# Warm-up matrix products of TensorE placed elsewhere in the first stage of a fused online-learning and SwiGLU kernel

### Which function is being tuned?

```python
# L0_attn_x: (16, 256, 128) float32; HIDDEN = 384
def step(W, inp):                       # one of 256 steps, 16 sequences at once
    xt, vt = inp
    y = xt @ W.T
    err = y - vt
    gW = scale * (err.T @ xt)
    return (W - eta * gW, y)
v = einsum('bsd,ed->bse', x, Wkv[d:, :]) + bkv[d:]
_, ys = scan(step, W0, (xs, vs))

x = x + layernorm(attn(layernorm(x), W0, Wkv, bkv, eta))
x = x + layernorm(ffn(layernorm(x), w_gate, w_up, w_down))
# ffn: h = silu(x @ wg.T) * (x @ wu.T); h @ wd.T, the weights int32 / 127
```

### Which lines change?

Eleven calls of the warm-up product stand ahead of the first transpose (four before), two behind it (six before), and one ahead of each of the first two squares of N (four and two before). Nothing else differs.

```diff
             pe.wait_ge(consts, 1)
-            keep_warm(4)
+            keep_warm(11)
             x_transposed(0)
-            keep_warm(6)
+            keep_warm(2)
             x_transposed(1)
             gram(0)
             setup(0)
             gram(1)
             setup(1)
-            keep_warm(4)
+            keep_warm(1)
             n_squared(0)
-            keep_warm(2)
+            keep_warm(1)
             n_squared(1)
             x_transposed(2)
             t_first(0)
```

### What did one profiled run look like?

One profiled execution on the slowest core, in us unless ns is written; L12 is line 12 of the kernel. 1 busy time (PEld: TensorE's weight loads), 2 busy tenths in 40 slices (PEclk: granted clock), 3 DMA queues, 4 the chain that ended last, 5 costly groups with the idle time before them and its releaser, 6 DMA issues.

```text
span 131.9 us, 3698 instructions
## 1 busy us (share of the span) xinstructions
PE 122.4 (93%) x1082; PEld 120.2 (91%) x1082; DVE 96.6 (73%) x378; ACT 99.0 (75%) x429; POOL 90.2 (68%) x200
## 2 busy tenths in 40 slices
PE   6199999999999999999999999999999999999950
PEld 5199899999999999999999999999999999878940
DVE  0748778988977997889877768776876869765540
ACT  3232978989998897988988998797988689785340
POOL 7666894894789958699788775665484944772270
PEclk9999999999999999999999999999999999999998
DMA  1337333300000000101000000101100010110102
GB/s 32 91 100 221 108 105 98 96 16 5 0 0 0 7 20 20 30 15 42 0 24 21 23 20 2 43 11 31 27 20 20 20 40 5 42 40 23 42 21 78
DMA packets 10242, 5.14 MB, mean 39 GB/s; under 512 B 880, under 2 KB 10224, under 8 KB 10224
## 3 DMA queue, kind: packets, MB, share of 16 engines
q1 hardware_dynamic: 10088, 4.85, 13.3%
q10 hardware_dynamic: 136, 0.07, 0.2%
HBM read 2.82 MB, written 2.10 MB: 37 GB/s over the span
## 4 chain that ended last, share of the span: by engine, by line
PE 85%; POOL 4%; ACT 2%; DMA 2%; DVE 2%; issue 1%; POOLq 0%
PE ps_down L1248 15%; PE ps_ffn L1235 8%; PE ps_ffn L1237 7%; PE ps_y L1205 5%; PE ps_y L1217 5%; PE ps_chain L1213 5%; PE ps_tgn L1265 5%; PE ps_tgn L1272 5%; PE ps_pq L1303 5%; PE ps_pq L1281 4%; PE ps_pq L1288 3%; PE ps_chain L1180 3%; PE ps_tgn L1259 3%; PE ps_pq L1295 3%; POOL rstd L313 3%; PE ps_ffn L1317 2%
## 5 line engine op out<-in xcount | busy, mean ns | idle before, releaser
L313 POOL TENSOR_TENSOR rstd<-meansq_eps,neg_half 128x2 f32<-128x2 f32 (+1 forms) x51 | 35.0, 687 | 4.0
L310 POOL TENSOR_TENSOR meansq_eps<-meansq,eps_col 128x2 f32<-128x2 f32 (+1 forms) x51 | 10.2, 200 | 25.2 <-ACT squares L446 25.1
L1248 PE MATMUL ps_down<-downT,h 128*128 128x128 f32 x180 | 24.2, 277 | 0.2
L1248 PEld LDWEIGHTS ps_down<-downT,h 128*128 128x128 f32 x180 | 21.9, 192 | 0.5 <-DVE X L894 0.5
L451 ACT ACTIVATE silu<-ps_ffn 128x256 f32<-128x256 f32 (+1 forms) x48 | 17.9, 377 | 5.4 <-PE ps_ffn L1237 4.4
L817 DVE SCALAR_TENSOR_TENSOR h<-ps_ffn,silu 128x256 f32<-128x256 f32 (+1 forms) x48 | 19.1, 406 | 0.8 <-ACT silu L451 0.4
L1235 PE MATMUL ps_ffn<-x3hi,gateT 128*128 128x256 f32 (+1 forms) x48 | 16.7, 348 | 0.6 <-DVE h L817 0.6
L470 ACT ACTIVATE xn<-X,shift,rstd 128x128 f32<-128x128 f32 x32 | 14.0, 486 | 2.4 <-POOL shift L326 2.4
L330 POOL TENSOR_SCALAR xs<-xn 128x256 f32<-128x256 f32 (+1 forms) x17 | 13.9, 823 | 0.1
L1235 PE MATMUL ps_ffn<-x3hi,upT 128*128 128x256 f32 (+1 forms) x48 | 13.5, 281 | 0.0
L1237 PE MATMUL ps_ffn<-x3lo,upT 128*128 128x256 f32 (+1 forms) x48 | 13.5, 281 | 0.0
(11 more groups left out here) (152 smaller groups left out, 364.1 us busy)
## 6 DMA issues: line engine op xcount, KB each, us to landing
out_dram<-X SPq DMA_DIRECT2D x32, 64.0 KB
X<-L_attn_x_dram SPq DMA_DIRECT2D x31, 64.0 KB
gate_i<-L_ffn_w_gate_dram SPq DMA_DIRECT2D x1, 192.0 KB, 2.8
up_i<-L_ffn_w_up_dram SPq DMA_DIRECT2D x1, 192.0 KB, 3.0
down_i<-L_ffn_w_down_dram SPq DMA_DIRECT2D x1, 192.0 KB, 3.6
X<-L_attn_x_dram ACTq DMA_DIRECT2D x1, 64.0 KB
w_rows<-L_attn_W_dram SPq DMA_DIRECT2D x1, 64.0 KB, 2.3
w_rows<-L_attn_Wkv_dram SPq DMA_DIRECT2D x1, 64.0 KB, 2.2
```

Of the source, the lines that this page charges most:

```text
L313: g.tensor_tensor(rstd[i][:, cols], meansq_eps[i][:, cols], neg_half[:, js], ALU.pow).then_inc(rstd_done[i], 1)
L1248: last = mm(down_rows(c, j), h[ffn_buffer(c)][t][:, j, :], downT[:, t, :], start=(t == 0), stop=(t == HT - 1))
```

### How fast was the old version?

| | |
|---|---|
| device time, median of 3 runs | 133.32 us (132.83 to 133.73) |
| device time of the profiled execution | 133.74 us |
| its span | 131.9 us |
| TensorE busy | 122.4 us (93%) |
| VectorE busy | 96.6 us (73%) |
| ScalarE busy | 99.0 us (75%) |
| GpSimd busy | 90.2 us (68%) |
| TensorE's share of the chain that ended last | 85% |
| busiest TensorE line of that chain | L1248 (`down`), 15% |
| warm-up line in that chain | L1180 (`keep_warm`), 3% |

### Did it help?

Faster: a run takes 1.2% less time than it did.

The kernel takes 131.36 us after the change (median of 4 runs, 131.29 to 131.62) against 133.07 us before (median of 4 runs, 132.82 to 133.73): a ratio of 0.9876, 95% interval 0.984 to 0.9913. That is 1.7 us less, and in that interval 1.2 to 2.1 us. The profiled execution of the changed kernel took 131.62 us, with a span of 129.8 us against 131.9 us.

A forecast was written before the change was run, and what follows sets the result against it. TensorE was taken to set the pace behind the start (busy 24.00 of 24.00 us from 16 to 40 us). The second square's gain, 12.80 - 10.1 = 2.7 us, less some 0.3 us for hand-overs, gave 130.9 us, range 130.2 to 132.2.

The forecast's parts named there:

- the eleven calls ahead would fill the idle time at almost no cost: Ahead of the first transpose: 22 passes take 5.1 us, end near 6.1 us and fill TensorE's 2.97 us of idle time.
- data holds the second square at about 10.1 us: Second square of N, at 12.80 us before, waits for N of unit 1, ready some 1.7 us earlier than 11.81.
- the sum: Second square of N moves from 12.80 to 10.1 us, 2.7 us gained, less some 0.3 us for hand-overs.
- the slow pace would end earlier: Early TensorE passes, twice slower, should turn fast sooner as TensorE works without a gap from 1.05 us; no size given.
- what the first stage gives back reaches the end: Behind the start TensorE sets the pace, so the early gain should reach the end if the other engines move along.
- the 0.3 us for hand-overs behind the second square: Some 0.3 us taken off the 2.7 us gain, for hand-overs where there was dense work before.
- The way to the other side: Idle pieces between 7 and 11 us keep TensorE slow behind the second square, costing 4 us: 134.6 us; slower-by-over-1% chance 0.05.

### Why was the prediction right, and what it missed?

The main cause of the outcome: warm-up products stood on the path between the first transpose and the squares of N, at TensorE's slow pace, and the change moved them into time in which TensorE waited for its first input. In the profiled execution before, that delayed the Gram matrices and with them N of unit 1, which VectorE began to write at 11.55 us, and then the second square of N itself, which started at 12.80, 0.99 us after N was complete. After the change VectorE writes that N from 9.62 us, and TensorE stands ready and waits for it: the square starts at 10.03 us. The 2.77 us gained there shrink to 2.16 at the next product and to 2.1 at the end of the span, and to 1.7 us between the median times, 133.07 and 131.36 us. Two things do this, and each is enough: with the calls behind the transpose reduced but four ahead of it the kernel took 131.56 us, with eleven ahead and all the old ones behind it 131.58 us, and with both 131.53 us, beside 133.03 us before.

Point by point:

- That the eleven calls ahead would fill the idle time at almost no cost: right. They took 5.06 us and ended at 6.11 us, 0.23 us before the first transpose could start. In a second profiled execution, in which xn was complete at 5.85 us, the transpose followed them at 5.91 with no idle time between; with four calls ahead it started at 5.79. That is some 0.1 us, and it did not reach the second square, which started at 10.04 and 10.13 us.
- That data holds the second square at about 10.1 us: right, 10.03 us, and TensorE's idle time there is put down to VectorE's write of N. The way to it was in part another. The forecast moved that N with the second transpose, by 1.7 us; the transpose moved by 1.43 us (8.92 to 7.49), the Gram matrix of unit 1 by 1.79 (9.99 to 8.20) and N by 1.93. In the changed kernel the Gram matrix was complete near 8.68 us, and N stood behind other sums in VectorE's order. That the sum met 10.1 us owes something to luck.
- That the slow pace would end earlier because TensorE works from 1.05 us without a gap: right, near 6.1 us in place of near 11.65, and between 3.9 and 7.1 us in all five profiled executions with eleven calls ahead, against 8.7 to 11.65 us in the three with four. In the first stage this was a second way to the same gain, not a further gain.
- That what the first stage gives back reaches the end: right. The lead was 2.14 us where the chain over the chunks starts and 2.1 us at the end of the span.
- The term that was mis-sized is the 0.3 us for hand-overs behind the second square. It measured 0.6 us, the fall of the lead from 2.77 to 2.16 us, and most of it was a new wait: VectorE reached its sums over the rows of unit 5 before they had landed, stood 0.84 us, and the first product waited behind them in VectorE's order. With only these sums put behind the first products, the stretch from the second square to the second product was 1.72 us in place of 2.22, and the kernel took 131.19 us against 131.53. The prediction looked at TensorE, ScalarE and VectorE's N, and not at what a VectorE that comes 2 us earlier would ask of the loads.
- The forecast, 130.9 us, lies 0.5 us under the 131.36 us measured. The mis-sized term is 0.3 us of this. The rest is that the sum was taken from a single profile of the kernel before, with a span of 131.9 us, and from a median of three times, 133.32 us. Eleven later executions had spans from 130.4 to 132.2 us, median 131.2: the profiled one was near the slow end. Of the 2.1 us between the two profiled spans, 1.7 us (1.2 to 2.1) are left between the medians.
- The way to the other side was that slow passes through 4 us of work behind the second square cost 4 us, 134.6 us in all. Its condition did not arise, as the fast pace began near 6.1 us. The nearest to it is the kernel with four calls ahead and few behind, whose passes stayed slow until some 11.4 us, 1.2 us behind its second square: it took 131.56 us. So slow passes up to there fitted into the time in which N and the load were waited for anyway; what 4 us of them cost was not measured.

### What carries over to other kernels?

Work that only keeps an engine busy belongs in front of its first input, where it waits in any case, and every such call behind that has to be held against the moment at which the next operand is ready, not against the gap in a trace of the old order. When the engine that was the limit gets ahead, read the order of the one that it now waits for: here VectorE wrote N of unit 1 only near 9.6 us, whichever way TensorE was sped up. When an engine off the path is going to arrive earlier, look up in its order which instruction reads a load, and what stands behind it: here that cost some 0.3 us of the gain, and in the one direct comparison a change of order gave it back (131.19 us against 131.53). When two parts of a change remove the same wait, each alone shows the whole gain, so that leaving one out says nothing of the other.

### What did the runs show of the hardware?

TensorE's column of the granted clock read 1.00 in each early stretch, also in those in which its passes took twice as long. The clock record kept with the trace begins only where the passes turn fast, at 11.65 us in the kernel before and at 6.11 us in the changed one, with nothing ahead of it, and the column reads 1.00 where there is no record; so the pace has to be read from the passes. Passes of a 128x128 product in float32 followed each other at (5.06 - 2.07) / 14 = 0.21 us in the warm-up ahead of the first transpose, and later at 0.11 us (the two passes of line 1205 that began at 14.71 us were followed by the next instruction at 14.94). The ratio is that of the two levels of 1.2 and 2.4 GHz.

The moment at which the fast pace began was not fixed by the program. With eleven calls from 1.05 us on, without a gap, it began near 3.9, 4.3, 6.1, 6.3 and 7.1 us in five profiled executions; where TensorE had stood idle from about 3.1 us to the first transpose, near 8.7, 11.4 and 11.65 us. "TensorE: Matmul & The Clock Gate" of the Trainium skill says, under "What's actually happening", that the point of transition varies because the monitor of TensorE's activity does not start anew with the kernel; it puts the variation at half a microsecond to either side, where the moments here lie 3 us apart under the same early program, and the measurement decides. That the phase of this monitor is the reason, no run here can show. The times vary with the kernel: before, 26 executions ran from 132.22 to 134.0 us, and the changed kernel's ten from 131.22 to 131.65. That the late and variable start of the fast pace makes up the spread before was argued from this, and not shown by an experiment.
